# The last chunk of an attention and expert kernel: its projection begun early, its later stages tile by tile

**Trace summary.** One profiled execution on the slowest core, in us unless ns is written; L12 is line 12 of the kernel. 1 busy time (PEld: TensorE's weight loads), 2 busy tenths in 40 slices (PEclk: granted clock), 3 DMA queues, 4 the chain that ended last, 5 costly groups with the idle time before them and its releaser, 6 DMA issues.

```text
span 2343.5 us, 64367 instructions; the slowest of 8 cores (2329.6 to 2343.5 us)
## 1 busy us (share of the span) xinstructions
PE 2019.1 (86%) x23499; PEld 831.9 (35%) x23728; DVE 918.8 (39%) x1852; ACT 2053.5 (88%) x2312; POOL 454.0 (19%) x515
## 2 busy tenths in 40 slices
PE   4759889998899998999978888989899889998847
PEld 2533333433334433334333333423343333433324
DVE  5732553334533345433322224323443333432344
ACT  4639889998899998989999999999999999999901
POOL 5853443114441133421100000000000000100000
PEclk9979999999999999999999999999999999999977
DMA  9551122021102111222461131112311113110110
GB/s 241 171 100 26 38 42 42 22 51 39 47 22 41 33 49 26 58 50 60 91 131 42 42 96 42 42 22 51 114 42 43 42 57 105 42 42 13 40 57 36
DMA packets 59000, 137.72 MB, mean 59 GB/s; under 512 B 12960, under 2 KB 33856, under 8 KB 52560
## 3 DMA queue, kind: packets, MB, share of 16 engines
q1 hardware_dynamic: 31136, 86.33, 14.8%
q0 software_dynamic: 27568, 47.27, 8.3%
HBM read 112.54 MB, written 33.59 MB: 62 GB/s over the span
## 4 chain that ended last, share of the span: by engine, by line
PE 56%; ACT 21%; DVE 9%; issue 8%; DMA 3%; POOL 2%; DVEq 0%; ACTq 0%; POOLq 0%; SPq 0%
ACT pt L1196 19%; PE psS L665 19%; PE psX L681 12%; PE psZ L698 7%; PE psP L607 5%; PE psP L599 4%; DVE zq L919 3%; PE psP L746 2%; DMA wv_s<-wv 2%; PE psP L711 2%; PE psP L734 1%; PE pn L746 1%; ACT zb L1175 1%; DVE zt L923 1%; DMA wk_s<-wk 1%
## 5 line engine op out<-in xcount | busy, mean ns | idle before, releaser
L1196 ACT ACTIVATE pt<-psS 128x1024 bf16<-128x1024 f32 x2048 | 1920.4, 1034 | 113.0 <-PE psS L665 107.5
L665 PE MATMUL psS<-Qb,Kb 64*64 64x512 bf16 x8192 | 847.8, 400 | 131.8 <-ACT pt L1196 102.8
L681 PE MATMUL psX<-pt,Vb 64*64 64x512 bf16 x4096 | 614.8, 387 | 0.3 <-ACT pt L1196 0.3
L681 PE MATMUL psY<-pt,Vb 64*64 64x512 bf16 x4096 | 608.0, 387 | 2.2 <-issue 2.2
L665 PEld LDWEIGHTS psS<-Qb,Kb 64*64 64x64 bf16 x8192 | 269.2, 104 | 845.0 <-issue 826.0
L698 PE MATMUL psZ<-pt,ones_s 128*32 128x512 bf16 x4096 | 318.4, 388 | 0.5 <-ACT pt L1196 0.5
L681 PEld LDWEIGHTS psX<-pt,Vb 64*64 64x64 bf16 x4096 | 249.3, 108 | 101.0 <-issue 21.0
L681 PEld LDWEIGHTS psY<-pt,Vb 64*64 64x64 bf16 x4096 | 227.1, 108 | 2.6 <-issue 2.6
L1281 POOL DMA_DIRECT2D attn_s<-anbuf x32 | 17.9, 559 | 784.2 <-DVE anbuf L955 717.5
L607 PE MATMUL psP<-hT,wk_s 128*128 128x512 bf16 x355 | 111.0, 411 | 39.5 <-DVE tes L835 22.3
L1237 POOL TENSOR_TENSOR Est<-tec,tos 128x512 bf16<-128x512 f32 x48 | 60.8, 1267 | 377.6 <-DVE toc L838 376.5
(11 more groups left out here) (171 smaller groups left out, 1677.5 us busy)
## 6 DMA issues: line engine op xcount, KB each, us to landing
Kb<-K_s SPq DMA_DIRECT2D x192, 128.0 KB, 4.2
Vb<-V_s SPq DMA_DIRECT2D x24, 1024.0 KB, 6.0
xb<-x SPq DMA_DIRECT2D x32, 512.0 KB, 5.8
V_s<-vst POOLq DMA_DIRECT2D x64, 128.0 KB, 2.4
x<-x SPq DMA_DIRECT2D x16, 512.0 KB, 9.1
out<-zb POOLq DMA_DIRECT2D x16, 512.0 KB, 5.0
K_s<-Est POOLq DMA_DIRECT2D x32, 128.0 KB, 2.2
K_s<-Ost POOLq DMA_DIRECT2D x32, 128.0 KB, 2.2
```

Source lines behind the costliest of these rows:

```text
L665: mm = te.matmul(psS[kh * 64:kh * 64 + 64, p * 1024 + hd * 512:p * 1024 + hd * 512 + 512], Kb[ks % 3][r:r + 64, k0:k0 + 64], Qb[u % 3][m][ ...
L681: mm = te.matmul(bank[hd * 64:hd * 64 + 64, :], Vb[vs % 2][r:r + 64, j * 128 + hd * 64:j * 128 + hd * 64 + 64], pt[r:r + 64, p0 + hd * 512 ...
L1196: sc.activation(pt[:, r * 1024:r * 1024 + 1024], psS[:, p * 1024:p * 1024 + 1024], AF.Exp, scale=SCALE).then_inc(s_se, 1)
```

**Timings so far.**

| | before |
|---|---|
| time, median of 3 runs (us) | 2382.32 (2341.5 to 2519.37) |
| the profiled execution (us) | 2345.01 |
| span of its slowest core, core 6 (us) | 2343.5 |
| ScalarE busy, share of the span | 88% |
| TensorE matmuls busy, share of the span | 86% |
| VectorE busy, share of the span | 39% |
| exponentials (line 1196), 2,048 of them: busy (us) | 1920.4 |

**Task.**

```python
q = (x @ Wq).reshape(b, s, 2 * H, hd)          # H = 16, hd = 32, x normalized, s = 4096
k = (x @ Wk).reshape(b, s, 2 * NUM_KV_HEADS, hd)
v = (x @ Wv).reshape(b, s, NUM_KV_HEADS, 2 * hd)
...
probs = softmax(q @ k^T)                       # after rope on q and k
w = probs[:, :, 0] - lam * probs[:, :, 1]
attn = jnp.einsum('bhqk,bhkd->bhqd', w, v)
rms = jax.lax.rsqrt(jnp.mean(attn * attn, axis=-1, keepdims=True) + EPS)
attn = attn * rms * subln_g * (1.0 - LAMBDA_INIT)
x = x + attn.reshape(b, s, H * 2 * hd) @ Wo    # first residual
...
weights = jax.nn.softmax(tokens @ gate_w)      # tokens = layernorm(x)
topk_w, topk_idx = jax.lax.top_k(weights, 2)
e0 = jax.nn.silu(tokens @ w0.T + b0)
e1 = jax.nn.silu(tokens @ w1.T + b1)
x = x + e0 * topk_w[0] * (topk_idx[0] == 0) + e1 * topk_w[1] * (topk_idx[1] == 1)
```

**Modification.** The reload of chunk 3 covers seven head pairs and waits for the last unit but one. Behind the loop TensorE runs the seven pairs of all eight output products (four tiles, two halves) into eight PSUM banks; the last unit's tile is written by VectorE straight into attT, and one matmul per product adds it. The layer norm, the transposes and the gate of chunk 3 go tile by tile, with ScalarE normalizing and copying out of PSUM; expert 1 goes by halves through SiLU, addition and store, and SyncE issues the stores. In every unit VectorE's inverse moves from steps 3 and 35 to steps 8 and 40 (behind the drain of psP), the squares from step 8 to 16, the unit's finish from 27 to 28, and ScalarE's two roots from steps 18 and 21 to 22 and 25.

```diff
 NORM_STEP = 25
-ROOT_STEPS = (18, 21)
+ROOT_STEPS = (22, 25)
 
...
     return values, sums
+
+
+def last_labels():
+
+    order = []
+    for t in range(4):
+        order += [("e", 3, 0, t, 0), ("e", 3, 0, t, 1)]
+        if t < 3:
+            order.append(("g", 3, t))
+        if t == 2:
+            order.append(("g", 3, 3))
+    return order + [("e", 3, 1, t, h) for t in range(4) for h in range(2)]
+
+
+LAST = last_labels()
+LAST_OUT = [("wo", 3, t, h) for t in range(4) for h in range(2)]
 
...
     PRO_BANKS = (psP, psX, psY, psZ, pr[0], pr[1])
-    END_BANKS = (psP, pn[0], pn[1], pn[2], pn[3])
+    OUT_BANKS = (psX, psY, psZ, psP, pn[0], pn[1], pn[2], pn[3])
+    END_BANKS = (psZ, psP, pn[0], pn[1], pn[2], pn[3])
 
...
             return psP
-        return END_BANKS[(k - FIRST_END) % 5]
+        if label in LAST_OUT:
+            return OUT_BANKS[LAST_OUT.index(label)]
+        return END_BANKS[LAST.index(label) % 6]
 
             return max(k - 5, 0)
-        return k if k < FIRST_END else k - 4
+        if k < FIRST_END:
+            return k
+        n = LAST.index(label)
+        return USE[LAST_OUT[2 + n] if n < 6 else LAST[n - 6]] + 1
 
...
         def load_chunk(c):
+            n = NCH if c < 3 else NCH - 1
             for b in range(2):
-                sp.wait_ge(s_ast[c][b], chunk_stored(c, b, NU - 1))
+                sp.wait_ge(s_ast[c][b], chunk_stored(c, b, NU - 1 if c < 3 else NU - 2))
             if c == 0:
                 sp.wait_ge(s_pu, USE[("wo", c - 1, 3, 1)] + 1)
-            sp.dma_start(out=attT.rearrange("p (g t) -> p g t", g=NCH)[:, :, :],
-                         in_=attn_v[:, :, c * 512:(c + 1) * 512]).then_inc(s_atl, 16)
+            sp.dma_start(out=attT.rearrange("p (g t) -> p g t", g=NCH)[:, 0:n, :],
+                         in_=attn_v[:, 0:n, c * 512:(c + 1) * 512]).then_inc(s_atl, 16)
             for t in range(4):
...
         for t in range(4):
-            sp.wait_ge(s_out[t], 64)
+            for h in range(2):
+                sp.wait_ge(s_y, 28 + 2 * t + h + 1)
+                sp.dma_start(out=out_d[3 * 512 + t * 128:3 * 512 + t * 128 + 128, h * 512:h * 512 + 512],
+                             in_=zb[t][:, h * 512:h * 512 + 512]).then_inc(s_fin[t], 16)
+        for t in range(4):
+            sp.wait_ge(s_out[t], 48)
+            sp.wait_ge(s_fin[t], 32)
 
...
             bank = open_use(label) if lo == 0 else bank_of(label)
-            if lo == 0:
+            if lo == 0 and c < 3:
                 te.wait_ge(s_pe, USE[("t", c, t, 1)] + 1)
+            if lo == 0 and c == 3:
+                te.wait_ge(s_te, 2 * t + 2)
             for cc in range(lo, hi):
...
 
+        def last_proj(t, h, lo, hi):
+            bank = bank_of(("wo", 3, t, h))
+            for cc in range(lo, hi):
+                mm = te.matmul(bank[:, :], attT[:, cc * 512 + t * 128:cc * 512 + t * 128 + 128],
+                               wo[:, cc * D + h * 512:cc * D + h * 512 + 512],
+                               start=(cc == 0), stop=(cc == NCH - 1), skip_group_check=True)
+            return mm
+
+        def turn_last(t):
+            te.wait_ge(s_h2, 12 + t + 1)
+            for a, bank in ((0, psX), (1, psY)):
+                if t == 0:
+                    te.wait_ge(s_pe, USE[("wo", 3, 0, a)] + 1)
+                else:
+                    te.wait_ge(s_te, 2 * (t - 1) + a + 1)
+                for j in range(4):
+                    f = (4 * a + j) * 128
+                    mm = te.transpose(bank[:, j * 128:j * 128 + 128], h2[t % 2][:, f:f + 128],
+                                      identf[:, :])
+                mm.then_inc(s_tt, 1)
+
         te.wait_ge(s_se, NTL)
-        for s in range(34):
-            for label in tail_of(3, s):
-                side(label, 0, NCH)
+        te.wait_ge(s_atl, 64)
+        for t, h in ((2, 0), (2, 1), (3, 0), (3, 1)):
+            last_proj(t, h, 0, NCH - 1)
+        te.wait_ge(s_pe, FIRST_END)
+        last_proj(1, 1, 0, NCH - 1)
+        te.wait_ge(s_zf, 2 * NU)
+        last_proj(1, 0, 0, NCH - 1)
+        te.wait_ge(s_xy, 2 * NU)
+        last_proj(0, 0, 0, NCH - 1)
+        last_proj(0, 1, 0, NCH - 1)
+        te.wait_ge(s_can, NU)
+        for t in range(4):
+            for h in range(2):
+                last_proj(t, h, NCH - 1, NCH).then_inc(s_pu, 1)
+        turn_last(0)
+        turn_last(1)
+        for label in LAST:
+            side(label, 0, NCH)
+            if label[0] == "g" and label[2] < 2:
+                turn_last(label[2] + 2)
 
...
                 ve.wait_ge(s_ast[qc][u % 2], chunk_stored(qc, u % 2, u - 2))
-            ve.scalar_tensor_tensor(anbuf[u % 2][:, :], t1[u % 2][:, :], gg[:, 0:1], zrep[:, :],
+            dst = anbuf[u % 2][:, :]
+            if u == NU - 1:
+                ve.wait_ge(s_pu, USE[("wo", 2, 3, 1)] + 1)
+                dst = attT[:, (NCH - 1) * 512:NCH * 512]
+            ve.scalar_tensor_tensor(dst, t1[u % 2][:, :], gg[:, 0:1], zrep[:, :],
                                     op0=ALU.mult, op1=ALU.mult).then_inc(s_can, 1)
...
                 take_values(2 * u)
-            if (ls == 3 and u >= 1) or (ls == 35 and u < NU):
-                invert()
-                spread(zq)
             label, lo, hi = part_of(u, ls)
                 after(*tail_slot(u, slot))
+            if (ls == 8 and u >= 1) or (ls == 40 and u < NU):
+                invert()
+                spread(zq)
             if ls == 8 and u >= 1:
                 second_map(u - 1)
+            if ls == 16 and u >= 1:
                 turn_squares(u - 1)
...
                     shift_product()
-            if ls == 27 and u >= 1:
+            if ls == 28 and u >= 1:
                 finish_unit(u - 1)
 
-        for s in range(34):
-            for label in tail_of(3, s):
-                take(label)
-            after(3, s)
+        def stats_last(t):
+            ve.wait_ge(s_pe, USE[("wo", 3, t, 1)] + 1)
+            ve.bn_stats(bst[:, 0:6], x1[t][:, 0:512])
+            step(ve.bn_stats(bst[:, 6:12], x1[t][:, 512:1024]))
+            step(ve.bn_aggr(mv[:, 2 * t:2 * t + 2], bst[:, 0:12]))
+            ve.tensor_scalar(rst[:, t:t + 1], mv[:, 2 * t + 1:2 * t + 2], float(EPS), None, op0=ALU.add
+                             ).then_inc(s_v2, 1)
+
+        def add_half(t, h):
+            ve.wait_ge(s_sil, 28 + 2 * t + h + 1)
+            f = slice(h * 512, h * 512 + 512)
+            ve.scalar_tensor_tensor(zb[t][:, f], zb[t][:, f], gs[:, 36 + t:37 + t], x1[t][:, f],
+                                    op0=ALU.mult, op1=ALU.add).then_inc(s_y, 1)
+
+        for t in range(4):
+            take(("wo", 3, t, 0))
+            take(("wo", 3, t, 1))
+            stats_last(t)
+        for label in LAST:
+            take(label)
+            if label == ("g", 3, 3):
+                first_choice(3)
+            if label == ("e", 3, 0, 3, 1):
+                gate_factors(3)
+                add_expert(3, 0, 0)
+                add_expert(3, 0, 1)
+            if label[0] == "e" and label[2] == 1:
+                t, h = label[3], label[4]
+                if h == 0 and t >= 1:
+                    add_half(t - 1, 1)
+                if h == 1:
+                    if t < 2:
+                        add_expert(3, 0, t + 2)
+                    add_half(t, 0)
+        add_half(3, 1)
 
...
                 between(*tail_slot(u, slot))
-        for s in range(34):
-            between(3, s)
+        def normalize_last(t):
+            sc.wait_ge(s_v2, 3 + t + 1)
+            sc.activation(rst[:, 8 + t:9 + t], rst[:, t:t + 1], AF.Ln).then_inc(s_l2, 1)
+            sc.activation(mv[:, 8 + t:9 + t], mv[:, 2 * t:2 * t + 1], AF.Identity, scale=-1.0
+                          ).then_inc(s_nm, 1)
+            sc.wait_ge(s_l2, 3 + t + 1)
+            sc.activation(rst[:, 4 + t:5 + t], rst[:, 8 + t:9 + t], AF.Exp, scale=-0.5
+                          ).then_inc(s_r2, 1)
+            sc.wait_ge(s_r2, 3 + t + 1)
+            sc.wait_ge(s_nm, 2 * t + 1)
+            sc.activation(rst[:, 12 + t:13 + t], mv[:, 8 + t:9 + t], AF.Identity,
+                          scale=rst[:, 4 + t:5 + t]).then_inc(s_nm, 1)
+            sc.wait_ge(s_nm, 2 * t + 2)
+            if t < 2:
+                sc.wait_ge(s_pu, USE[("t", 2, t + 2, 1)] + 1)
+            else:
+                sc.wait_ge(s_tt, 2 * (t - 2) + 2)
+            sc.activation(h2[t % 2][:, :], x1[t][:, :], AF.Identity, bias=rst[:, 12 + t:13 + t],
+                          scale=rst[:, 4 + t:5 + t]).then_inc(s_h2, 1)
+
+        def keep_last(t):
+            for a, bank in ((0, psX), (1, psY)):
+                sc.wait_ge(s_tt, 2 * t + a + 1)
+                sc.wait_ge(s_h2t, 2 * (12 + t - 2) + a + 1)
+                sc.copy(h2f[t % 2][:, a * 512:a * 512 + 512], bank[:, :]).then_inc(s_te, 1)
+
+        def silu_half(t, h):
+            sc.wait_ge(s_pe, USE[("e", 3, 1, t, h)] + 1)
+            sc.activation(zb[t][:, h * 512:h * 512 + 512], zb[t][:, h * 512:h * 512 + 512], AF.Silu
```

(29 more changed lines are left out.)

**Forecast.** After the last exponential a chain of engines was taken to bound the kernel: first normalized tile at 2249, TensorE's 53 us plus 3 of waits to 2305, about 10 more to 2315 us against 2343.5; range 2297 to 2343.

**After the run.** Run time went down by 4.8%.

The changed kernel takes 2231.48 us (median of four runs, 2230.44 to 2232.16). Its ratio to the kernel before is 0.9516 with a 95% interval of 0.9491 to 0.9541: 4.8% faster, about 113 us, where 28 us were forecast. Two of the four runs of before (2382.32 and 2519.37 us) fell into a slower state that any kernel can meet on this chip, so the ratio rests on the other two, 2341.5 and 2348.35.

A forecast was written before the change was run, and what follows sets the result against it.

The forecast's parts named there:

- The prediction's sum: End of the kernel: TensorE's 53 us plus 3 of waits to 2305, about 10 more to 2315, against 2343.5.
- a side effect: Main loop: with the new order, TensorE's idle behind VectorE may shrink by some us.
- The main loop changes only in order: Main loop: inverse after the first drain of psP, roots four steps later; no gain entered for it.
- 15.1 us for the keys: Main loop: TensorE's idle behind VectorE at the keys, read from the profile, which may shrink by some us.
- The prediction's strongest way to no gain: Main loop: later roots make ScalarE wait, 1 us in each of 31 units, giving 2345 us.
- the estimate of 4.1 with six allowed: Main loop: VectorE needs about 4.1 steps for the squares, with six allowed.
- The first normalized tile: End: ready at 2249, from 3.5 us of VectorE per tile and 2 allowed for ScalarE.
- the last store: End: last half tile's addition, SiLU, addition and half-size store finish the kernel about 10 us after 2305.
- at the clocks of before: End, TensorE: transposes 8 us, four gates 14, sixteen expert products 31, together 53 us at unchanged clocks.
- 3 us of waits: End: TensorE's waits for turned tiles, 3 us added to its 53, giving 2305.
- a higher clock: End: denser matmuls may raise TensorE's clock and save up to 10 us more.
- faster by over 2%: Whole kernel: outcome given chance 0.13, beside 0.83 for within 2% and 0.04 for slower by over 2%.

**Why the prediction was wrong.**

**The main cause.** Seven tenths of the gain come from the order of the loop, which the prediction took for neutral. With only the loop's order changed (inverse, squares, finish and roots moved) and the old end, the kernel took 2262.15 us (ratio 0.9651, 82 us less); with the new end alone it took 2309.92 (ratio 0.9849, 35 us less). In the old loop VectorE emptied the PSUM bank psP too late, because four small copies stood ahead of that drain and stretched from 0.7 to some 3.6 us beside GpSimd's products; TensorE waited for the bank, and ScalarE for TensorE's scores, 107.5 us before and 31.8 after. The prediction's sum, which held the end alone, came close to what the end alone gave (2315 us against 2309.92); what it called a side effect gave most.

**The step that failed.** "The main loop changes only in order", it said, and TensorE's idle behind VectorE, 15.1 us for the keys, "may shrink by some us". So the loop stood in the sum at nothing, where it was worth 82 us. Three things were missed there.

- The wait was read from one row. All of TensorE's waits for the drain of psP came to 41.7 us in the first half of the loop (18 waits on core 6).
- A wait of TensorE was taken for its own price. ScalarE lost 68 us behind these 41.7, because after each of the 18 waits the next matmuls ran while the granted clock was at 0.50, the lower of TensorE's two levels, 1.2 GHz. With idle work put ahead of the drain in six units of the changed kernel, waits of 0.46, 1.42 and 1.96 us, behind which the clock stayed up, cost ScalarE 0.5, 1.5 and 2.0; waits of 3.05 and 3.87, behind which it fell, cost 5.8 and 5.6. Two waits of 1.70 us in before, behind which it fell too, cost 3.4 each, so the length of a wait alone does not set its price.
- The reason stood in the same view as that row, some lines below it (busy us, mean ns of one, idle before):

```profile
L919 DVE COPY zq<-zr 32x16 f32<-32x16 f32 x112 | 60.5, 540 | 4.0
```

The copies of the inverse took 540 ns in the mean between 300 and 1200 us, for 32x16 numbers, while their median over the trace is 166 ns. They wait while GpSimd multiplies; standing ahead of the drain, they push it past the time at which TensorE wants psP. With the copies written as reductions, in the old order, the longest took 164 ns, and the kernel ran at 0.9752 of the time before. The Trainium skill's page "SBUF — State Buffer", section "Who interferes with whom", says that a copy may take the port pair that VectorE shares with GpSimd and then blocks against it, and that a reduction on this chip never does. The traces agree: up to 2,650 ns for a copy, 164 at most for the reduction, beside the same products of GpSimd.

Either cure, the new order or copies that do not block, brought units 1 to 13 from 844.5 us to 783.2 or 785.1. They are not independent: the new order puts the drain first and also moves the copies away from GpSimd's products. Copies that do not stretch are enough by themselves; whether the drain's place would be, with copies still stretched, was not run. Units 19 to 31 gained 12 us, and only from the order: there TensorE's wait for VectorE to copy turned tiles out of PSUM fell from 7.5 to 3.0 us, which is a part of it; the rest was not traced to a wait.

**The loss that was feared did not come.** The prediction's strongest way to no gain was that later roots make ScalarE wait, 1 us in each of 31 units. In the trace of after the roots wait once, for 11.0 us behind the last unit, as they do in before, and never in the loop; the squares took 3.7 to 4.3 us, 3.9 to 4.6 steps, so the estimate of 4.1 with six allowed was sound.

**The end.** The steps were right and one term was too large. The first normalized tile was put 6 us behind the last unit's tile and came after 6.4; the last store was put at 10 us behind the last expert matmul, and the span ended 9.2 after it. Between these, 53 us of TensorE "at the clocks of before" and 3 us of waits were forecast, 56 in all; it took 43.5 us (2177.8 to 2221.3). The prediction allowed up to 10 us for a higher clock and set it aside as an upside: a gate came down from 3.56 to 1.69 us, and the granted clock of that stretch was 0.89 to 0.92. With all gates ahead of the experts, and nothing else changed, gates took 3.21 us at a granted clock of 0.50 and the end grew by 7 us, so more than half of the 12.5 us that were forecast too many comes from setting gates and transposes between expert matmuls. The end as a whole became 38 us shorter in the traces (35 by the ratio of the run with the new end alone), where 28 were forecast.

**The chances.** With the end's 28 us as the only term, "faster by over 2%" got 0.13. ScalarE's 107.5 us of idle time ahead of its exponentials, on an engine busy for 88% of the span, was on the page and was the number to ask about before a change of the loop's order was called small.

**What to carry to other kernels.**

When one engine empties the only bank that another refills, put that drain ahead of everything that can wait, and price a late drain by what the engine at the end of the chain loses, clock included, not by the wait itself. A small instruction whose mean is several times its median is worth a look at what runs beside it: here four copies of 32x16 numbers, held up by GpSimd, cost the kernel 58 us. Changes of order deserve an entry in the sum like any other change: look at where the idle time of the busiest engine falls within a period, and ask which moved instruction stands in front of it.

**What was not expected of the hardware.**

TensorE's clock stayed at its lower level, granted 0.50 (1.2 GHz), through 18 us in which TensorE was busy for 17.76 us with transposes and gates, in the kernel that runs these ahead of all expert matmuls; with expert matmuls set between the same transposes and gates, 0.89 to 0.92 was granted. In both it had fallen behind a wait of 4.6 us for the first normalized tile. What the clock follows was not tested.

In each of the four runs of the changed kernel, two or four cores that stand next to each other in number finished last, the slowest of them 8 to 11 us after the slowest of the rest. In the profiled one these are cores 6 and 7, with a mean granted clock of 0.967 where the others have 0.976 to 0.978:

```profile
core 4: 2214.1 us, clock 0.977
core 5: 2221.7 us, clock 0.977
core 6: 2230.5 us, clock 0.967
core 7: 2226.5 us, clock 0.967
```

The difference arises in unit 0, which takes 72.5 us on core 6 at a granted clock of 0.78 and 64.3 on core 4 at 0.94. The slowest core sets the time, so these cores hide some 9 us. The kernel with the gates ahead of the experts had no such cores in three of its runs (2228.06 to 2230.95 us); in its profiled one, which took 2246.06, cores 0 to 3 showed a lower mean clock (0.960 to 0.964). Cores without the difference took 2217 us in the median of the changed kernel's runs and 2224 us in that kernel's, so its end, 7 us longer, is seen there though the times do not show it. What makes the cores differ in unit 0 stays open.
